# A graph layer's edge sort: ranks in two PSUM banks by turns, other slots for its steps, and an output bias moved into a weight matrix

### What does this kernel compute?

```python
def _L0_gnn_ref(x, edge_row, edge_col, edge_val, weight, learnable_diag, bias):
    gathered = edge_val[:, None] * x[edge_col]
    e1 = jax.ops.segment_sum(gathered, edge_row, num_segments=N_NODES)
    e2 = e1 * (learnable_diag + 1.0)
    e4 = x - e2
    return e4 @ weight + bias
...
xn = _layernorm(x, axis=-1)
x = x + _L0_gnn_ref(xn, src, dst, edge_weight, ...) + _L0_mix_ref(xn[None], ...)[0]
x = x + _L0_ffn_ref(_layernorm(x, axis=-1)[None], ...)[0]
# _L0_ffn_ref: slice_weights = softmax over 64 slices, for each of 8 heads;
# out_x = slice_weights @ out_slice per head;  result = out_x @ W_out + b_out
```

### Which lines change?

The ranks of a quad alternate between two PSUM banks: the bank of tile j receives the rest of tile j-2 (`after`), the whole of tile j-1 (a matrix of ones) and then the triangle of tile j. Each bank begins with the start positions, from a row that GpSimd now makes per quad and one matmul each instead of four together. One-hots, clearing and permutation, and the record sums get later slots, and the message product is two steps. In the last stage the bias matmul is gone: `b_out` is added once to the rows of head 0 in `pmat`, whose slice weights sum to one. The chain semaphores of VectorE are one.

```diff
+                def start_row(q, par):
+
+                    later(pool, b_startfree, 2 * q - 2)
+                    pool.tensor_tensor(startrow[:, par, :, :].rearrange("b m (t k) -> b m t k", k=2),
+                                       starts8[:, :, :].rearrange("b m (t k) -> b m t k", k=2),
+                                       gsb[:, :].rearrange("b (t q k) -> b t q k", t=2, k=2)[:, :, bass.ds(q, 1), :]
+                                       .rearrange("b t o k -> b (t o) k").unsqueeze(1).to_broadcast([NBLK, NBLK, 2, 2]),
+                                       ALU.mult).then_inc(b_start, 1)
...
-                scatter(0, 0)
-                with pool.Fori(0, (NQ - 1) // 2) as pair:
+                with pool.Fori(0, (NQ - AHEAD) // 2) as pair:
                     for k in range(2):
-                        scatter(2 * pair + (1 + k), (1 + k) % 2)
+                        start_row(2 * pair + (AHEAD + k), (AHEAD + k) % 2)
+                        scatter(2 * pair + k, k)
...
-                def rank_start(q, par):
-
-                    later(pe, b_rank, 8 * q - 8)
-                    for s in range(NS):
-                        nc.tensor.matmul(pr[:, par, 0:RW], gsb[:, bass.ds(column(q, s), 1)].to_broadcast([NBLK, P]),
-                                         starts8[:, s, :, :].rearrange("b m s -> b (m s)"), start=(s == 0), stop=False,
-                                         skip_group_check=True)
-
-                def own_rank(j):
+                def rank(j):
+                    e = j % 2
+
                     def step(q, par):
-                        pe.wait_ge(b_oh, 4 * q + j // 2 + 1)
-                        nc.tensor.matmul(pr[:, par, 0:RW], own[:, :], ohb[:, j, :, :], start=False,
-                                         stop=False, skip_group_check=True).then_inc(b_r, 1)
-                    return step
-
-                def rest_rank(j):
-                    def step(q, par):
-
-                        pe.wait_ge(b_rank, NJ * q + j + 1)
-                        last = nc.tensor.matmul(pr[:, par, 0:RW], after[:, :], ohb[:, j, :, :], start=False,
-                                                stop=False, skip_group_check=True)
-                        if j % 2:
+                        bank = pr[:, e, 0:RW]
+                        if j < 2:
+                            pe.wait_ge(b_start, q + 1)
+                            later(pe, b_rank, NJ * q - 1 + e)
+                            last = nc.tensor.matmul(bank, ones98[:, :], startrow[:, par, :, :].rearrange("b m s -> b (m s)"),
+                                                    start=True, stop=False, skip_group_check=True)
+                            last.then_inc(b_startfree, 1)
+                        else:
+                            pe.wait_ge(b_rank, NJ * q + j - 1)
+                            last = nc.tensor.matmul(bank, after[:, :], ohb[:, j - 2, :, :], start=False, stop=False,
+                                                    skip_group_check=True)
+                        if j > 0:
+                            last = nc.tensor.matmul(bank, ones16[:, :], ohb[:, j - 1, :, :], start=False, stop=False,
+                                                    skip_group_check=True)
+                        if j > 2 and j % 2:
                             last.then_inc(b_ohfree, 1)
+                        if j % 2 == 0:
+                            pe.wait_ge(b_oh, 4 * q + j // 2 + 1)
+                        nc.tensor.matmul(bank, own[:, :], ohb[:, j, :, :], start=False, stop=False,
+                                         skip_group_check=True).then_inc(b_r, 1)
                     return step
...
-                steps = [(2.9, fold), (15.7, rank_start), (2 * WID + 0.9, clear_perm), (2 * WID + 8.9, destinations)]
-                steps += [(WID + 2 * j, own_rank(j)) for j in range(NJ)]
-                steps += [(WID + 2 * j + 1.6, rest_rank(j)) for j in range(NJ - 1)]
-                steps += [(2 * WID + 4 * m + 2.8, permute(m)) for m in range(4)]
-                steps += [(7.2, transpose_xn), (9.8, y_rows)]
+                steps = [(2.9, fold), (2 * WID + 4.7, clear_perm), (2 * WID + 8.9, destinations)]
+                steps += [(WID + 2 * j, rank(j)) for j in range(NJ)]
+                steps += [(2 * WID + 4 * m + 5.3, permute(m)) for m in range(4)]
+                steps += [(7.2, transpose_xn), (9.8, y_rows(0)), (11.8, y_rows(1))]
...
-                steps += [(4 * m + 4.2, onehot(m)) for m in range(4)]
+                steps += [(4 * m + 7.4, onehot(m)) for m in range(4)]
...
-                steps += [(3 * WID + 0.3, records), (2 * WID + 11, summed), (2 * WID + 12, positions)]
+                steps += [(3 * WID + 3.2, records), (2 * WID + 11, summed), (2 * WID + 12, positions)]
...
-                nc.vector.tensor_copy(pmat[:, :, :], pd[:, :, :])
+                nc.vector.tensor_copy(pmat[:, 1:NPAIR, :], pd[:, 1:NPAIR, :])
+                nc.vector.tensor_copy(pmat[DH:P, 0, :], pd[DH:P, 0, :])
+                nc.vector.tensor_tensor(pmat[0:DH, 0, :], pd[0:DH, 0, :], bo[:, :], ALU.add)
...
-                nc.tensor.matmul(po[:, q % 2, 0:D], ones3[:, :], b2_3[:, :], start=True, stop=False)
                 pe.wait_ge(g_l[q], n)
```

More of the change, by code:

```diff
@@ L60, with __init__ @@
 class Chain:
-    def __init__(self, engine, sem):
-        self.engine, self.sem, self.n = engine, sem, 0
+    def __init__(self, engine, sem, n=0):
+        self.engine, self.sem, self.n = engine, sem, n
     def __call__(self, instruction):
@@ L121, in gps_layer @@
         b1_3 = sb("b1_3", [3, D], BF16)
-        b2_3 = sb("b2_3", [3, D], BF16)
         bl_3 = sb("bl_3", [3, INNER], BF16)
@@ L161, in gps_layer @@
         after = esb("after", [P, P], F16)
-        starts8 = esb("starts8", [NBLK, NS, NBLK, NS], BF16)
+        starts8 = esb("starts8", [NBLK, NBLK, NS], BF16)
+        ones98 = esb("ones98", [NBLK, P], BF16)
+        ones16 = esb("ones16", [P, P], F16)
         gsb = esb("gsb", [NBLK, NCK], BF16)
@@ L220, in gps_layer @@
         a_poolc = sem("a_poolc")
-        a_chain = sem("a_chain")
+        v_chain = sem("v_chain")
+        linked = []
         a_keys = sem("a_keys")
@@ L235, in gps_layer @@
         NPOOLC = 8
-        NPOOL = 25
+        NPOOL = 27
         zall = NTX * P * 2
@@ L312, in _ @@
                 pool.memset(maskl[:, :], 1.0).then_inc(a_poolc, 1)
-                pool.memset(starts8[:, :, :, :], 0.0).then_inc(a_poolc, 1)
+                pool.memset(starts8[:, :, :], 0.0).then_inc(a_poolc, 1)
                 pool.memset(beforef[:, :], 1.0).then_inc(a_poolc, 1)
                 pool.memset(oneb[:, :], 1.0).then_inc(a_pool, 1)
+                pool.memset(ones98[:, :], 1.0).then_inc(a_pool, 1)
+                pool.memset(ones16[:, :], 1.0).then_inc(a_pool, 1)
                 pool.memset(onef[:, :], 1.0).then_inc(a_pool, 1)
@@ L339, in _ @@
                 select(beforef[:, :], ALU.is_ge, 0.0, -1, [[1, P]], -1, a_pool)
-                select(starts8[:, :, :, :], ALU.not_equal, float(GS), 0, [[1000, NS], [-1, NBLK], [-1000, NS]], 1, a_pool)
+                select(starts8[:, :, :], ALU.not_equal, float(GS), 0, [[-1, NBLK], [0, NS]], 1, a_pool)
                 select(own[:, :], ALU.is_ge, 0.0, -1, [[1, P]], -1, a_poolc)
@@ L428, in _ @@
             def _(dve):
-                link = Chain(dve, a_chain)
+                link = Chain(dve, v_chain)
                 nc.vector.memset(srci[:, EFULL:ECOL], NBLK * P)
@@ L501, in _ @@
                 dve.wait_ge(a_sums, 5)
+                linked.append(link.n)
         phase.close()
@@ L516, in gps_layer @@
         pos = sb("pos", [P, 2, NS * 2], I32)
+        startrow = sb("startrow", [NBLK, 2, NBLK, NS], BF16)
         recs = sb("recs", [P, 2, NS, 2 * GS, 2])
@@ L536, in gps_layer @@
         blf = wx1[0:3, :, :].rearrange("p c n -> p (c n)")
-        row1, row1b, row2 = r1[:, 2, D:2 * D], zer[0:3, 0:D], zer[0:3, D:2 * D]
+        row1, row1b = r1[:, 2, D:2 * D], zer[0:3, 0:D]
         pr = ps("pr", [P, 2, 512])
@@ L547, in gps_layer @@
         b_w = sem("b_w")
-        b_xl = sem("b_xl")
-        b_chain = sem("b_chain")
         b_small = sem("b_small")
@@ L555, in gps_layer @@
         b_ohfree = sem("b_ohfree")
+        b_start = sem("b_start")
+        b_startfree = sem("b_startfree")
         b_r = sem("b_r")
@@ L577, in gps_layer @@
         b_yst = sem("b_yst")
-        NBW = 18
+        NBW = 17
         WID = 16
         DEPTH = 5
+        AHEAD = 3
         def pipeline(engine, steps):
@@ L611, in stores @@
                                  ).then_inc(b_yst, 16)
-                load_x(sp, XA, NXL).then_inc(b_xl, 16)
+                load_x(sp, XA, NXL).then_inc(a_x, 16)
                 with sp.Fori(0, NQ) as q:
@@ L622, in _ @@
                 link = Chain(pool, b_plchain)
+                def start_row(q, par):
[5 more added lines that the diff above has]
+                                       ALU.mult).then_inc(b_start, 1)
```

(56 more changed lines are left out.)

### Where does the old version spend its time?

The page is one execution under the profiler, slowest core; times in us unless marked ns, Lnnn a source line. Parts: engine busy times, 40 slices in busy tenths (PEclk is TensorE's granted clock), DMA queues, the critical chain, the costliest instruction groups (busy, mean ns, idle before and its releaser), DMA issues. The chain is left out here.

```text
span 3748.7 us, 56873 instructions
## 1 busy us (share of the span) xinstructions
PE 3057.8 (82%) x12821; PEld 1941.4 (52%) x12821; DVE 1928.0 (51%) x5197; ACT 940.2 (25%) x3785; POOL 2199.6 (59%) x2335
## 2 busy tenths in 40 slices
PE   7667777777775888888888789888888888887698
PEld 3334444444443555555555456565556565564476
DVE  8576666666665555555555444444444444443211
ACT  2221222212211222222222033333333333333000
POOL 5233433433434777777777777777777777773022
PEclk9765556556555999999999999999999999998799
DMA  4100000000002444444444444444444444443255
GB/s 158 55 26 31 29 28 31 29 28 31 26 31 65 121 119 119 120 119 120 119 120 116 115 126 136 132 133 136 131 132 135 132 135 132 134 132 76 92 185 156
DMA packets 206046, 373.87 MB, mean 100 GB/s; under 512 B 46363, under 2 KB 119416, under 8 KB 206004
## 3 DMA queue, kind: packets, MB, share of 16 engines
q0 software_dynamic: 101920, 247.37, 24.2%
q1 hardware_dynamic: 101922, 124.14, 10.2%
q10 hardware_dynamic: 2162, 1.87, 0.2%
HBM read 303.96 MB, written 69.24 MB: 100 GB/s over the span
## 5 line engine op out<-in xcount | busy, mean ns | idle before, releaser
L1222 POOL DMA_INDIRECT X<-message_rows,idxs x1764 | 1678.0, 951 | 563.2 <-issue 541.2
L1463 DVE TENSOR_SCALAR ohw<-ion,place_c,weight_c 128x128 f32<-128x128 f32 x1782 | 629.6, 362 | 1110.6 <-PE pacc L1326 1085.3
L1326 PE MATMUL pacc<-X,ohw 128*128 128x256 f32 x3528 | 1003.7, 396 | 136.5 <-DMA X<-message_rows,idxs 106.5
L1326 PEld LDWEIGHTS pacc<-X,ohw 128*128 128x128 f32 x3528 | 628.9, 193 | 489.9 <-issue 214.6
L644 POOL DMA_INDIRECT sorted_edges<-recs,pos x392 | 390.1, 995 | 603.6 <-DVE recs L904 493.0
L1344 PE MATMUL pS<-wkv,xt 128*128 128x512 f32 x784 | 374.6, 600 | 28.3 <-DVE both_ L1515 28.3
L1288 ACT ACTIVATE shared<-pl,nmx 128x64 f32<-128x64 f32 x784 | 234.2, 325 | 551.7 <-DVE nmx L1571 540.6
L854 DVE TENSOR_REDUCE raw<-pr 128x4 int32<-128x392 f32 x392 | 219.9, 561 | 204.1 <-PE pr L745 203.9
L769 PE MATMUL pperm<-val,place 128*128 128x96 bf16 x1568 | 174.7, 270 | 138.2 <-DVE val L889 138.1
L753 PE MATMUL pr<-ohb,after 128*128 128x392 f16 x343 | 160.5, 468 | 150.5 <-DVE raw L854 150.5
L769 PEld LDWEIGHTS pperm<-val,place 128*128 128x128 bf16 x1568 | 136.8, 126 | 245.6 <-DVE val L889 224.9
(11 more groups left out here) (290 smaller groups left out, 3904.7 us busy)
## 6 DMA issues: line engine op xcount, KB each, us to landing
X<-message_rows,idxs POOLq DMA_INDIRECT x1764, 2.8
xt<-xn_transposed SPq DMA_DIRECT2D x196, 128.0 KB, 2.4
slice_weights_t<-shared SPq DMA_DIRECT2D x98, 256.0 KB, 2.3
st<-slice_weights_t SPq DMA_DIRECT2D x98, 256.0 KB, 2.6
xn_transposed<-xnt SPq DMA_DIRECT2D x49, 256.0 KB, 2.3
message_rows<-ybb SPq DMA_DIRECT2D x49, 256.0 KB, 2.1
out_x<-ob POOLq DMA_DIRECT2D x97, 128.0 KB, 2.0
big<-in_x SPq DMA_DIRECT2D x8, 1280.0 KB
```

The source lines that it names most:

```text
L1222: pool.indirect_dma_start(out=X[:, u, :], out_offset=None, in_=y_d, in_offset=bass.IndirectOffsetOnAxis(ap=idxs[:, u:u + 1], axis=0)).then ...
L1326: nc.tensor.matmul(pacc[:, r, 0:D], ohw[:, u, :], X[:, u, :], start=(u == 0), stop=(u == RT - 1)).then_inc(c_xfree[u], 1)
L1463: nc.vector.tensor_scalar(ohw[:, u, :], ion[:, :], place_c[:, bass.ds(t, 1)], weight_c[:, bass.ds(t, 1)], ALU.is_equal, ALU.mult).then_inc ...
```

### How long did it take before?

| what | value |
|---|---|
| time, median of 3 runs | 3747.14 us (3743.4 to 3750.48) |
| the profiled execution: its own time | 3750.34 us |
| the profiled execution: span in the trace | 3748.7 us |
| mean granted TensorE clock, share of full speed | 0.853 |
| TensorE matmul busy | 3057.8 us (82%) |
| VectorE busy | 1928.0 us (51%) |
| GpSimd busy | 2199.6 us (59%) |
| ScalarE busy | 940.2 us (25%) |

### What happened to the run time?

The edit saved 4.7% of the run time.

The changed kernel takes 3569.28 us (median of 4 runs, 3567.77 to 3573.08); the kernel before took 3745.27 us beside it. The ratio is 0.9531, 95% interval 0.9514 to 0.9547: 176 us less.

The account below looks back on a forecast made before the run. The prediction took the sort to be held by VectorE and TensorE waiting for each other, with TensorE the new bound, and the last stage as TensorE-bound: 3747 - 196 (sort) - 27 (bias matmul) = 3524 us, predicted 3525, range 3455 to 3610.

Parts of the forecast that it names:

- the taking of turns between VectorE and TensorE: In the sort, neither engine is full and each waits for the other; two banks let a reduction run beside the next step's matmuls.
- About 6 us a quad of waiting on each engine: In the sort, VectorE and TensorE each lose about 6 us per quad to waiting for each other; the change breaks this.
- TensorE was to be the bound: New sort bounds per quad: TensorE 14.5 + 1.9 = 16.4 us at clock 0.59, VectorE 13.4 us.
- a fuller TensorE's higher clock: In the sort, TensorE's 16.4 us a quad would be less if a fuller TensorE is granted more clock; no size given.
- The quad was to take 16.3 us and the sort to give 196 us: With uneven segments between two ranks left over, a quad falls from 20.3 to 16.3 us: 4.0 x 49 = 196 us saved.
- the forecast's own bound: TensorE's 16.4 us per quad in the sort, at the clock of 0.59.
- The forecast's case for a slower kernel: Clock stays low; added matmuls and GpSimd's product fall into the sort's chain, 1.5 us a quad: 3794 us; slower 0.05.
- The bias matmul's 27 us: In the TensorE-bound last stage, a few small VectorE operations, once, replace the bias matmul: 27 us saved, nearly in full.

### Why the time fell inside the range, though not by the cause forecast

The main cause of the measured outcome: the steps of the sort got new slots, and these alone, without the second PSUM bank, take most of the time off, in good part because TensorE is then granted its full clock for more of the time. With the new slots and one bank (the bias matmul left in) the kernel took 3594.01 us, 152 us less than before, where the whole change took off 176; its sort was 158 us shorter, where the whole change made it 164 us shorter. A quad (one pass of the sort over 32 edge columns; there are 49) took 17.1 us for 20.2. Of these 3.1 us 1.8 are TensorE's busy time, with the very same matmuls (12.7 us for 14.5, at a clock of 0.70 for 0.60), and 1.3 its idle time. With the whole change, which has four wide matmuls more a quad, the busy time fell to 11.7 us at a clock of 0.79, the idle time only from 5.7 to 5.2 us. And idle matmuls put into the waits of the kernel before, with no slot and no wait moved, raised the clock to 0.90 and made the sort 102 us shorter.

Point by point:

- Two banks were to end the taking of turns between VectorE and TensorE: as the source of the gain, this step failed. The banks do let the reductions overlap (VectorE waits 2.2 us a quad for the own-tile matmul, 3.6 us with one bank), but on top of the moved slots their net share of the sort is 846.4 - 840.0 = 6.4 us. Each slot moved by itself in the kernel before won more: the permutation and the record sums 148 us, the one-hots 106, the message product in two steps 59, all three 152; and each raised the clock, to 0.80, 0.74 and 0.68 from 0.60.
- About 6 us a quad of waiting on each engine was to be broken up: half failed. VectorE's wait for rank matmuls and one-hots fell from 6.0 to 2.2 us a quad. TensorE's waiting was only gathered elsewhere: 3.5 of its 5.2 us now lie ahead of the matmul that clears the permutation's bank.
- TensorE was to be the bound, with 14.5 + 1.9 = 16.4 us a quad at the clock of 0.59: failed. The clock was taken as given, with a fuller TensorE's higher clock as a side remark; it was a large part of the effect. TensorE was busy for 11.7 us a quad, with 23 wide matmuls in place of 19, and VectorE, 85% busy, became the fuller engine.
- The quad was to take 16.3 us and the sort to give 196 us: the quad took 16.9 us, the sort gave 164. That the two quads lie so close is luck: 16.3 is less than the 16.4 us of the forecast's own bound, though waits were to be left over besides, and what was measured is 11.7 us of work and 5.2 us of waiting. The 32 us that are missing are less than what the GpSimd product that makes each quad's start row cost, which the sum had at nothing: in 35 of 49 quads it held up a one-hot of VectorE (0.55 us by itself, mostly 1.84 us beside the product of 0.94 us), and with that product moved to ScalarE the kernel took 3528.65 us, 40.6 us less, at 16.1 us a quad. The Trainium skill states in "SBUF — State Buffer", section "Who interferes with whom", that a VectorE instruction with two inputs in SBUF contends with a GpSimd instruction that reads SBUF, and in its section "Summary: rules for kernel authors" that the second one to issue blocks fully until the first is done; the trace agrees with the contention: the one-hot that starts 0.07 us after the product takes 1.31 us. The trace shows starts and not issues; by the starts, a one-hot that begins 0.19 us ahead of the product is held up as well (1.57 us).
- The forecast's case for a slower kernel named this hold-up and a clock that stays low. The hold-up came, worth about 41 us, the low clock did not.
- The bias matmul's 27 us were to be saved nearly in full: mis-sized. The last stage became 17.5 us shorter (12 and 13 us in two other kernels with the same last stage). Two output buffers held it: VectorE stood 144.6 us for stores, and with four buffers the kernel took 3552.24 us, 17 us less. Freed of that limit the bias matmul was worth more than its busy time, (2.14 - 1.73) x 98 = 40 us.

So the forecast of 3525 us was 44 us low: 32 us in the sort, 10 in the last stage, and the rest lies within the spread of the runs before (3741.75 to 3750.48 us). The banks' worth can be priced as well: beside moved slots, and with the start row made by ScalarE, they give 846.4 - 798.7 = 47.7 us of sort, of which the GpSimd product took 41.3 back.

What stays open is how the 158 us of the moved slots divide between clock and waits. The idle matmuls show that the clock can give 102 us, but at 0.90 and with their own time in it; with all three slots moved and one bank the clock was 0.70 and the idle time smaller (4.4 us). That the three moves don't add up fits a common cause, and doesn't measure it. Nor was the kernel before run with two banks and its old slots, so how much of the same time the banks would have won by themselves is not shown.

### What carries over to other kernels?

When two engines take turns, look at the granted clock of the stage before pricing TensorE: here it was 0.60, and moving one group of steps some three slots away from what it waits for gave most of the gain (148 of 176 us), with no new buffers or matmuls, though TensorE's idle time fell by only 0.6 us a quad. Price work put on an "idle" GpSimd by what VectorE runs beside it, not by GpSimd's own room. When work leaves the bounding engine, name the next limit first: here two output buffers kept more than half of the 40 us.

### What did the hardware show unexpectedly?

- Added idle work made a stage faster: 41 matmuls of zeros in each quad of the kernel before raised the clock of the sort from 0.60 to 0.90, and a quad took 18.0 us in place of 20.2. The Trainium skill states in "TensorE: Matmul & The Clock Gate", section "Part 1: The HAM clock gate", that a gate lets half or all of the clock through depending on how busy TensorE has been; the two levels in the stretches (0.50 and 1.00) agree.
- With the change, a full clock survived a stretch with little work: 0.91 in 4.0 us of which TensorE was busy 0.67, behind 6.5 us at 1.00; in the 3.8 us after it the clock was 0.50, though TensorE was busy for 3.44 of them.
- A bias matmul of three rows with 0.28 us of busy time cost 0.41 us a tile, in a stage that only TensorE bounded: 2.14 us a tile with it, 1.73 us without it and with four output buffers.
